# Attention block on eight cores: the probability sum of a head folded to 64 partitions, and a modulation row's products spread over two units

## The edit

For heads 0 to 14 the last block's addition writes the total into PSUM bank 3 instead of `prob_sum`. ScalarE copies its partitions 64 to 127 to SBUF (`upper_half`), VectorE adds them to partitions 0 to 63 (`fold`). ScalarE's HI copy then fills partitions 0 to 63 of `sum_hl[HI]`, and the LO part, now on VectorE, fills partitions 64 to 127 of the same tile, so that one matmul with the ones adds both. The last block of the next head's scores waits for that LO part, as it overwrites bank 3. `k_hi` comes ahead of the sum's copies in every unit. Head 15 stays as it was. The products of a modulation row are now two in one unit of VectorE (between `fold` and `sum_lo`) and two in the next, and the rows start one unit later.

```diff
-PART_UNIT = {ROW_GA: -1, ROW_SB: 4, ROW_CB: 6, ROW_GB: 8}
+PART_UNIT = {ROW_GA: -1, ROW_SB: 5, ROW_CB: 7, ROW_GB: 9}
+FOLD_FROM = 0
+F = P // 2
+        upper = prob[0:F, 0, :]
+        def folds(u):
+            return FOLD_FROM <= u < LAST
 # GpSimd, unit u
-                pool.wait_ge(s_sumhi, u + 1)
-                pool.tensor_tensor(sum_hl[:, LO, :], prob_sum[:, :], as_f32(sum_hl[:, HI, :]), ALU.subtract).then_inc(s_sumlo, 1)
+                if not folds(u):
+                    ...
 # ScalarE
+            def upper_half(u):
+                act.wait_ge(s_psum, u + 1)
+                if u > FOLD_FROM:
+                    act.wait_ge(s_fold, u - FOLD_FROM)
+                act.activation(upper, ps[ST - 1][F:P, :], ACT.Copy).then_inc(s_upper, 1)
             def sum_hi(u):
-                act.wait_ge(s_psum, u + 1)
                 if u:
                     act.wait_ge(s_sum, u)
-                act.activation(sum_hl[:, HI, :], prob_sum[:, :], ACT.Copy).then_inc(s_sumhi, 1)
+                if folds(u):
+                    act.wait_ge(s_fold, u - FOLD_FROM + 1)
+                    act.activation(sum_hl[0:F, HI, :], ps[ST - 1][0:F, :], ACT.Copy).then_inc(s_sumhi, 1)
+                else:
+                    ...
-                if u < GROUP:
+                if u < LAST and (u < GROUP or folds(u)):
                     k_hi(u + 1)
+                if folds(u):
+                    upper_half(u)
                 if u < LAST:
                     sum_hi(u)
 # VectorE
-                        ins = dve.scalar_tensor_tensor(prob_sum[:, :], probs(u, j), inv_sum[:, j:j + 1], prob_sum[:, :],
+                        total = ps[j][:, :] if folds(u) and j == ST - 1 else prob_sum[:, :]
+                        ins = dve.scalar_tensor_tensor(total, probs(u, j), inv_sum[:, j:j + 1], prob_sum[:, :],
+            def fold(u):
+                dve.wait_ge(s_upper, u - FOLD_FROM + 1)
+                dve.tensor_tensor(ps[ST - 1][0:F, :], ps[ST - 1][0:F, :], upper, ALU.add).then_inc(s_fold, 1)
+            def sum_lo(u):
+                dve.wait_ge(s_sumhi, u + 1)
+                dve.tensor_tensor(sum_hl[F:P, HI, :], ps[ST - 1][0:F, :], as_f32(sum_hl[0:F, HI, :]),
+                                  ALU.subtract).then_inc(s_sumlo, 1)
                 if u < LAST:
                     k_lo(u + 1)
+                if folds(u):
+                    fold(u)
+                if u + 1 in PART_OF and u >= 0:
+                    row_part(PART_OF[u + 1], range(KT // 2))
+                if folds(u):
+                    sum_lo(u)
                 if ends is not None:
                     row_finish(ends)
                 if starts is not None:
-                    row_part(starts)
+                    row_part(starts, range(KT // 2, KT))
 # TensorE
                 for j in range(ST):
+                    if folds(u - 1) and j == ST - 1:
+                        pe.wait_ge(s_sumlo, u)
                     product(ps[j][:, :], ...)
-                for p in (LO, HI):
-                    ins = pe.matmul(ps[BANK_SUM][:, :], ones_r[:, :], sum_hl[:, p, :], start=p == LO, stop=p == HI)
+                if folds(u):
+                    ins = pe.matmul(ps[BANK_SUM][:, :], ones_r[:, :], sum_hl[:, HI, :], start=True, stop=True)
+                else:
+                    ...
```

More of the change, by code:

```diff
@@ L173, in adaln_block @@
         s_psum, s_sumhi, s_sumlo, s_sum = sem("s_psum"), sem("s_sumhi"), sem("s_sumlo"), sem("s_sum")
+        s_upper, s_fold = sem("s_upper"), sem("s_fold")
         s_vraw, s_vsum, s_vhi, s_vlo = sem("s_vraw"), sem("s_vsum"), sem("s_vhi"), sem("s_vlo")
@@ L422, in _ @@
                     split_wv(u + 1)
-                pool.wait_ge(s_sumhi, u + 1)
-                pool.tensor_tensor(sum_hl[:, LO, :], prob_sum[:, :], as_f32(sum_hl[:, HI, :]), ALU.subtract).then_inc(s_sumlo, 1)
+                if not folds(u):
+                    pool.wait_ge(s_sumhi, u + 1)
+                    pool.tensor_tensor(sum_hl[:, LO, :], prob_sum[:, :], as_f32(sum_hl[:, HI, :]), ALU.subtract).then_inc(s_sumlo, 1)
                 for h in heads:
@@ L481, in exps @@
                     act.wait_ge(s_psum, u)
+                if u == LAST:
+                    act.wait_ge(s_fold, LAST - FOLD_FROM)
                 for j in range(ST):
@@ L485, in exps @@
                                    accum_out=row_sum[:, j:j + 1]).then_inc(s_prob, 1)
+            def upper_half(u):
[3 more added lines that the diff above has]
+                act.activation(upper, ps[ST - 1][F:P, :], ACT.Copy).then_inc(s_upper, 1)
             def sum_hi(u):
-                act.wait_ge(s_psum, u + 1)
                 if u:
                     act.wait_ge(s_sum, u)
-                act.activation(sum_hl[:, HI, :], prob_sum[:, :], ACT.Copy).then_inc(s_sumhi, 1)
+                if folds(u):
+                    act.wait_ge(s_fold, u - FOLD_FROM + 1)
+                    act.activation(sum_hl[0:F, HI, :], ps[ST - 1][0:F, :], ACT.Copy).then_inc(s_sumhi, 1)
+                else:
+                    act.wait_ge(s_psum, u + 1)
+                    act.activation(sum_hl[:, HI, :], prob_sum[:, :], ACT.Copy).then_inc(s_sumhi, 1)
             def v_copy(u):
@@ L586, in _ @@
                     act.preload_act_table(ACT.Silu)
-                if u < GROUP:
+                if u < LAST and (u < GROUP or folds(u)):
                     k_hi(u + 1)
+                if folds(u):
+                    upper_half(u)
                 if u < LAST:
                     sum_hi(u)
-                if GROUP <= u < LAST:
+                if GROUP <= u < LAST and not folds(u):
                     k_hi(u + 1)
@@ L723, in accumulate, with row_part @@
                 dve.tensor_tensor(res[:, t, :], ps[bank][:, :], res[:, t, :], ALU.add).then_inc(s_acc, 1)
-            def row_part(r):
+            def row_part(r, blocks=range(KT)):
                 dve.wait_ge(d_row[r], 16)
@@ L730, in row_part @@
                 total = part if r else ps[BANK_SUM][:, :]
-                dve.tensor_scalar(total, row_in[r][:, 0, :], cS[:, 0:1], None, ALU.mult).then_inc(s_part, 1)
-                for j in range(1, KT):
+                if 0 in blocks:
+                    dve.tensor_scalar(total, row_in[r][:, 0, :], cS[:, 0:1], None, ALU.mult).then_inc(s_part, 1)
+                for j in blocks:
+                    if j == 0:
+                        continue
                     dve.wait_ge(s_part, KT * r + j)
@@ L1004, in query_sums @@
                     pe.wait_ge(s_vsum, u)
-                for p in (LO, HI):
-                    ins = pe.matmul(ps[BANK_SUM][:, :], ones_r[:, :], sum_hl[:, p, :], start=p == LO, stop=p == HI)
+                if folds(u):
+                    ins = pe.matmul(ps[BANK_SUM][:, :], ones_r[:, :], sum_hl[:, HI, :], start=True, stop=True)
+                else:
+                    for p in (LO, HI):
+                        ins = pe.matmul(ps[BANK_SUM][:, :], ones_r[:, :], sum_hl[:, p, :], start=p == LO, stop=p == HI)
                 ins.then_inc(s_sum, 1)
```

## The program it belongs to

```python
h = layernorm(x) * (1 + ca) + sa                 # x is 512 x 512 per core
q, k, v = split(h @ w_qkv)                       # 16 heads of 128
probs = softmax(q @ k.T / sqrt(128), axis=-1)    # 512 x 512 per head
values = einsum('bhqk,bhkd->bhkd', probs, v)     # v[k] times the sum of probs[:, k] over all queries
x = x + ga * (values @ w_o)
h = layernorm(x) * (1 + cb) + sb
x = x + gb * ffn(h)                              # gate, up, down; 512 -> 1408 -> 512, integer weights
# sa, ca, ga, sb, cb, gb = silu(c) @ wmod, six rows of 512
```

## Baseline

| what | value |
|---|---|
| time, median of 3 runs | 318.06 us (317.93 to 320.08) |
| profiled execution, its own time | 318.79 us |
| its span on the slowest core | 316.9 us |
| PE busy | 306.8 us (97%), 1468 matmuls |
| DVE, ACT, POOL busy | 207.2 us (65%), 177.5 us (56%), 148.8 us (47%) |
| chain that ended last | PE 86%, DVE 3%, DMA 3%, ACT 2% |
| granted TensorE clock on that core | 0.998 |

### Its profile

The page is one execution under the profiler, slowest core; times in us unless marked ns, Lnnn a source line. Parts: engine busy times, 40 slices in busy tenths (PEclk is TensorE's granted clock), DMA queues, the critical chain, the costliest instruction groups (busy, mean ns, idle before and its releaser), DMA issues.

```text
span 316.9 us, 4226 instructions; the slowest of 8 cores (314.7 to 316.9 us)
## 1 busy us (share of the span) xinstructions
PE 306.8 (97%) x1468; PEld 256.8 (81%) x1468; DVE 207.2 (65%) x361; ACT 177.5 (56%) x338; POOL 148.8 (47%) x129
## 2 busy tenths in 40 slices
PE   7789999999999999999999999999999999999994
PEld 7678868888888888888888888888877899888882
DVE  2588897677883795578884756647677959333325
ACT  3357567667566674747666675855791437353210
POOL 1163856999675657383865667472810210000002
PEclk9999999999999999999999999999999999999999
DMA  7992972375477229523363441300320008600003
GB/s 166 303 316 58 259 203 80 89 222 134 167 209 280 79 78 300 164 88 132 99 201 93 138 168 35 132 0 2 105 93 3 0 0 239 257 3 2 0 3 134
DMA packets 12695, 39.90 MB, mean 126 GB/s; under 512 B 1792, under 2 KB 2048, under 8 KB 12160
## 3 DMA queue, kind: packets, MB, share of 16 engines
q1 hardware_dynamic: 12240, 39.21, 40.2%
q10 hardware_dynamic: 432, 0.40, 0.4%
HBM read 38.55 MB, written 1.05 MB: 125 GB/s over the span
## 4 chain that ended last, share of the span: by engine, by line
PE 86%; DMA 3%; DVE 3%; issue 2%; ACT 2%; POOL 1%; SPq 1%; POOLq 0%; DVEq 0%; ACTq 0%
PE bank L933 80%; DMA w_int<-wmod_cols 3%; PE bank L1006 2%; PE bank L949 2%; DVE prob_sum L700 1%; ACT bank L484 1%; PE bank L1058 1%; PE bank L1067 1%; ACT prob L484 1%; SPq L290 1%; PE bank L1035 0%; POOL res L434 0%; DVE prob_sum L698 0%; POOL silu L404 0%; ACT hF L516 0%
## 5 line engine op out<-in xcount | busy, mean ns | idle before, releaser
L933 PE MATMUL bank<-hT_hl,w_hl 128*128 128x512 f32 (+1 forms) x676 | 153.5, 382 | 0.4 <-DVE q_hl L706 0.4
L933 PEld LDWEIGHTS bank<-hT_hl,w_hl 128*128 128x128 f32 x676 | 123.5, 188 | 25.2 <-issue 0.8
L362 POOL TENSOR_TENSOR w_hl<-wqkv_raw,w_hl 128x512 fp32r<-128x512 f32 x48 | 62.1, 1308 | 37.0 <-ACT w_hl L455 34.1
L933 PE MATMUL bank<-wo_hl,v_hl 128*128 128x512 f32 x208 | 50.0, 390 | 0.0
L684 DVE TENSOR_REDUCE neg_max<-bank 128x1 f32<-128x512 f32 x64 | 43.3, 690 | 8.6 <-PE bank L933 8.6
L484 ACT ACTIVATE bank<-bank,neg_max 128x512 f32<-128x512 f32 x60 | 39.6, 660 | 14.2 <-DVE neg_max L684 14.2
L933 PE MATMUL bank<-k_hl,q_hl 128*128 128x512 f32 x192 | 46.1, 389 | 0.0
L933 PEld LDWEIGHTS bank<-wo_hl,v_hl 128*128 128x128 f32 x208 | 38.9, 188 | 8.1
L933 PEld LDWEIGHTS bank<-k_hl,q_hl 128*128 128x128 f32 x192 | 36.0, 188 | 7.6
L700 DVE SCALAR_TENSOR_TENSOR prob_sum<-bank,inv_sum,prob_sum 128x512 f32<-128x512 f32 x45 | 33.7, 748 | 1.1
L388 POOL TENSOR_TENSOR v_hl<-v_sum,v_hl 128x512 fp32r<-128x512 f32 x15 | 19.5, 1298 | 28.9 <-ACT v_hl L503 28.8
(11 more groups left out here) (130 smaller groups left out, 367.3 us busy)
## 6 DMA issues: line engine op xcount, KB each, us to landing
w_int<-wffn SPq DMA_DIRECT2D x15, 768.0 KB, 6.1
wqkv_raw<-wqkv SPq DMA_DIRECT2D x15, 512.0 KB, 4.8
wqkv_raw<-wqkv SPq DMA_DIRECT2D x18, 256.0 KB, 3.0
wo_raw<-wo SPq DMA_DIRECT2D x16, 256.0 KB, 4.1
hF<-wmod_rows SPq DMA_DIRECT2D x3, 1024.0 KB, 7.3
wqkv_raw<-wffn SPq DMA_DIRECT2D x3, 768.0 KB, 5.8
w_int<-wmod_cols SPq DMA_DIRECT2D x4, 512.0 KB, 11.4
res<-x SPq DMA_DIRECT2D x4, 256.0 KB, 4.5
```

The source lines that it names most:

```text
L362: return pool.tensor_tensor(w_hl[:, h % 2, LO, cols], wqkv_raw[:, h % 2, a, :, :].rearrange("p k n -> p (k n)"), as_f32(w_hl[:, h % 2, HI, ...
L933: ins = pe.matmul(out_, lhsT_hl(left), rhs_hl(right), start=start and n == 0, stop=stop and n == len(passes) - 1)
```

## On the chip

The edit cost 6.4% of the run time.

| | before | changed |
|---|---|---|
| median | 318.12 us (8 runs, 317.93 to 320.08) | 338.83 us (8 runs, 338.10 to 358.42) |
| ratio changed / before | | 1.0636 (95% interval 1.0579 to 1.0694) |
| profiled execution | 318.79 us | 338.64 us |
| matmuls | 1468 | 1453 |

The forecast was 317.9 us, in a range of 316.7 to 319.3. In all eight of these executions of the changed kernel TensorE's clock was lowered on four to eight cores. The eight of the kernel before took 317.93 to 320.08 us, and in the one that was profiled every core had a mean granted clock of 0.996 or more. So the number 338.8 can't be understood without the clock.

What follows compares the result with a forecast made beforehand. TensorE was taken as the limit nearly everywhere, with other engines binding unit 1 and the end. The terms +1.5 - 2.8 + 0.2 + 0.9 = -0.2 us gave 317.9 us, range 316.7 to 319.3 us.

Steps and rivals of the forecast that it cites:

- Unit 1: First modulation row's last three operations come behind fold, high copy and low part, so TensorE starts unit 2 about 1.5 us late.
- Units 2 to 13: TensorE never idles there, so each unit saves one matmul of 0.23 us: 12 x 0.23 = 2.8 us.
- splitting the rows over two units: Modulation rows halved over two units: costs and brings nothing, because VectorE has slack there.
- Lateness of ScalarE in units 3 and 4: ScalarE runs 0.7 to 1.2 us late against TensorE, near the 1.2 us before v's start; 0.2 us allowed.
- Unit 14: TensorE's saving just there is hidden by the end, where ScalarE has a copy more and waits for the fold.
- The end: ScalarE's extra copy and wait for the fold in unit 14 start head 15's exponentials about 0.9 us later.

Runs made afterwards that it cites:

- the first three runs: Second chip: changed kernel with head 0 unfolded, 316.72 us; changed kernel with unit 1's pause filled by seven matmuls, 318.15; kernel before with two VectorE additions, 321.39.

## Review

### Why the prediction was wrong

**The main cause of 338.8 us is the clock.** The forecast took TensorE's granted clock to stay at 0.998, where it was before, and did not say so; that is the step that failed. On four to eight cores in each of the eight executions the clock was lowered. In the profiled one it stood at 0.81 from about 45 to 204 us on six cores, and the matmuls there went at 0.260 us each where an untouched core of the same execution had 0.224; over 605 matmuls that is 21.5 us, against spans of 336.8 us on that core and 313.6 and 314.7 us on the two untouched ones. These two ended 1.1 us earlier than the same cores before (315.8 and 314.7). The 14 untouched cores of the eight executions have a median span of 315.1 us, as long as the changed kernel's cores on the other chips. So with the clock up, the changed instructions do not make the kernel slower.

The Trainium skill, TensorE: Matmul & The Clock Gate, section "Seeing it yourself", tells of a peak-current limiter that takes a die to 13/16 of the clock, which is 0.81, once three of its cores run dense matmuls, and holds it while the load lasts. The level agrees with the trace. The rest does not: the kernel before kept all eight cores at 1.00 from 46 to 203 us with TensorE busy throughout, the fall came to pairs of cores (4 and 5 fell, 6 and 7 of the same die did not), and it ended at about 204 us although TensorE stayed busy without a gap.

**What let it fall is open.** An execution is said to fall here when some core's mean clock is under 0.98. On the first occasion the changed kernel fell in 8 of 8 executions and the kernel before, by its times, in none of 8; whether these sixteen ran on one chip is not known. On two other chips the same changed kernel fell in 1 of 21, and the kernel before beside it in 1 of 50. So the regular fall goes with this kernel, if at all, only in some place or at some time that these two chips did not show; whether it was the chip or its condition at that hour is not told apart. For a single fall neither the fold nor the pause is needed: the kernel before, which has neither, fell in 2 of 75 executions on three chips, at 339.92 and 359.93 us.

The first suspect for the regular fall was the pause: TensorE stops for 1.52 us at 38.9 us in unit 1, and about 5 us after it starts again the clock falls. Against it: the two untouched cores had the same pause (1.54 us on core 6), and the kernel before with a pause of 1.6 us or of 2.44 us built in fell in 0 of 20. With the changed kernel's pause filled by seven matmuls it fell in 0 of 20 on two chips and in 2 of 10 on a third. In those two executions some cores had a mean clock of 0.814 to 0.819, so they were lowered nearly from start to end, and no pause at 38.9 us can have begun that. So the pause was not sufficient on these chips, and a filled pause does not rule out every fall. None of this was tried where the changed kernel always falls. There neither the pause nor its rival, the fold's extra work on VectorE and ScalarE, was tested.

**At full clock the sum came out near, partly by luck.** The forecast was -0.2 us. The median span of the cores with their clock up was 315.1 us against 315.5 for the kernel before beside it on one chip and 315.3 against 315.6 on another, and the ratios of the times were 0.9972 (0.9932 to 1.0012) and 0.9994 (0.9958 to 1.0029), no difference clear of noise. By terms, from core 3 of one execution of each kernel, a unit counted from the start of its scores:

- Unit 1, forecast +1.5 us: the fold, the wait for ScalarE's high copy and the low part push back the end of the first modulation row, and all of unit 1 with it. The unit took 13.17 us where it took 11.75, +1.42. (The forecast's own terms add up to 1.6, and the 0.24 us that it read as idle time ahead of the first sum is 0.11 in the rows.) With head 0 left unfolded the kernel was 1.35 us shorter (313.95 against 315.3 us).
- Units 2 to 13, forecast -2.8 us from twelve matmuls at 0.23: they took 163.14 us where they took 165.56, -2.42. The price was right, as a unit without a modulation row took 13.83 us instead of 14.05. What was missed is the last modulation row, as splitting the rows over two units was said to cost nothing: the unit in which its matmuls run took 14.58 us instead of 14.51, with a matmul less, so 0.3 us was lost. There VectorE ended the row's last products 0.61 us after the unit's scores began, before 0.41, and q's low part 8.91 us after, before 8.70. TensorE is ready for v 0.22 us sooner than before, and v now starts 0.67 us after the row's matmuls instead of 0.46. The trace gives no idle time for it, because a matmul is counted busy with its latency.
- Lateness of ScalarE in units 3 and 4, forecast +0.2 us: not seen, unit 3 took 11.10 us instead of 11.34 and unit 4 13.83 instead of 14.05.
- Unit 14, whose saving was said to be hidden by the end: it took 11.11 us instead of 11.33, -0.22, and that comes on top of the cost at the end.
- The end, forecast +0.9 us: head 15's exponentials start 3.09 us after its scores began, before 2.26, as ScalarE has more to do in unit 14. From these scores to head 15's sum it took 11.17 us against 10.36, +0.81, and the idle time ahead of that sum grew from 0.22 to 1.26 us. Leaving head 14 alone unfolded was not run.
- The freed GpSimd: neither a gain nor a cost is seen. It was not run alone.

That adds up to +1.42 - 2.42 - 0.22 + 0.81 = -0.41 us. The saving was forecast 0.4 us too large and the costs, with unit 14's saving set against them, 0.6 us too large, and the two errors offset each other.

So 15 matmuls, worth 3.4 us on a TensorE that is busy 97% of the time, left 0.3 to 0.4 us, mainly because head 0 and head 14 fold where VectorE and ScalarE set the pace. Folding heads 1 to 14 alone gave a median span of the cores 1.65 to 1.85 us below the kernel before (313.95 against 315.6, 313.75 against 315.6).

### What to carry to other kernels

Ahead of every other reading of a matmul-bound kernel, look at the granted clock of each core, and where cores of one execution differ by it, count the matmuls of one stretch on both: the busy share was above 99% on both here, while the counts were 605 and 701. A time that a lowered clock made belongs to that chip or hour until the same kernel has run elsewhere, and an experiment on the trigger needs the unaltered kernel beside it on the same chip; the first three runs here lacked it. Work moved from TensorE to VectorE and ScalarE is nearly free where these have slack, and costs more than it brings in the first and last unit of a pipeline, where they already hold TensorE up (+1.42 and +0.81 us here, for 0.22 us a matmul). Leaving the first unit as it was gave 1.35 us back; the last was not tried. The stall of 0.2 us ahead of v in unit 10 stood in no idle time, as a matmul is counted busy with its latency; it was found by comparing the starts of the same units before and after.

### What was not expected of the hardware

- In the profiled execution of the changed kernel a stretch at 0.81 of the clock starts between 44 and 45.5 us and ends between 203.5 and 205 us on all six cores, and TensorE's load goes on past its end (112 matmuls in the next 25 us at a clock of 1.00).
- Cores share it in pairs: 0 and 1, 2 and 3, 4 and 5, 6 and 7 had the same clock within 0.01 in every fallen execution, also where only one pair fell clearly (the kernel before at 339.92 us: cores 4 and 5 at 0.900, the others 0.987 or more).
- At 0.81 of the clock the matmuls of 512 columns slowed by 0.260/0.224 = 1.16, less than 1/0.81 = 1.23.
- Two VectorE additions from SBUF to SBUF of 128 x 512 took 1.75 us each while GpSimd was at work, where operations with an operand in PSUM took 0.69 us. One operation with both operands in SBUF, the last of the first modulation row, took 1.56 us with GpSimd at work (the kernel before with the shorter pause) and 0.69 us with GpSimd done (with the longer one).
